# Weight loads moved into the sync queues of the norm and mixture stages, and attention that loads its own operand stacks

**Profiler page.** How to read it: one execution, slowest core, us unless ns; L and a number is a source line. 1 busy time by engine, 2 the same in 40 slices (tenths; PEclk the granted TensorE clock), 3 DMA queues, 4 the chain that set the end, 5 groups by cost and what they waited for, 6 DMA issues and landing times. The chain is left out here.

```text
span 3455.3 us, 48318 instructions
## 1 busy us (share of the span) xinstructions
PE 2492.4 (72%) x13164; PEld 1406.5 (41%) x13165; DVE 1824.6 (53%) x4471; ACT 1043.5 (30%) x1906; POOL 544.1 (16%) x495
## 2 busy tenths in 40 slices
PE   5588868767528387878799995744597368888697
PEld 3233335544315123333466673423365233333354
DVE  2477745532235378877455553896122436666442
ACT  3255542211012034444322211112132224544343
POOL 0000000140130234444100000332401300000111
PEclk9799988788759668787899997876699586998898
DMA  6322103022233311110000002000211251221000
GB/s 199 95 57 51 40 22 123 26 71 75 63 120 88 91 25 38 37 37 19 25 1 1 0 1 98 0 0 20 77 61 47 75 146 29 50 46 31 4 0 25
DMA packets 137642, 174.09 MB, mean 50 GB/s; under 512 B 20102, under 2 KB 120118, under 8 KB 136470
## 3 DMA queue, kind: packets, MB, share of 16 engines
q1 hardware_dynamic: 111702, 143.94, 14.8%
q0 software_dynamic: 13824, 16.93, 1.8%
q10 hardware_dynamic: 11968, 11.54, 1.0%
HBM read 108.21 MB, written 64.05 MB: 50 GB/s over the span
## 5 line engine op out<-in xcount | busy, mean ns | idle before, releaser
L1092 ACT ACTIVATE stage_E<-stage_S 128x513 f32<-128x513 f32 x800 | 470.6, 600 | 573.8 <-PE stage_S L931 294.2
L874 PE MATMUL stage_slot<-layer_KS,layer_QS 96*128 96x512 bf16 x768 | 351.7, 459 | 201.0 <-DVEq L950 80.2
L1004 DVE TENSOR_REDUCE stage_mx<-stage_slot 128x1 f32<-128x512 f32 x512 | 327.9, 686 | 66.2 <-PE stage_slot L874 61.2
L931 PE MATMUL stage_S<-layer_QS,layer_KS 104*128 104x257 bf16 (+1 forms) x1536 | 324.0, 303 | 18.5 <-ACT stage_E L1092 14.1
L844 PE MATMUL stage_AV<-stage_E,layer_VG 128*32 128x257 f32 (+1 forms) x3072 | 281.9, 456 | 14.8 <-ACT stage_E L1092 13.9
L2261 PE MATMUL stage_gu<-stage_xT,FW 128*128 128x342 f32 x816 | 255.4, 457 | 0.0
L874 PEld LDWEIGHTS stage_slot<-layer_KS,layer_QS 96*128 96x128 bf16 x768 | 79.7, 104 | 425.9 <-DVE stage_mx L1004 140.7
L1000 DVE CUSTOM_DVE_ANT_0 stage_scr<-stage_slot,stage_G 128x512 f32<-128x512 f32 x256 | 172.3, 687 | 58.9 <-PE stage_slot L874 34.9
L931 PEld LDWEIGHTS stage_S<-layer_QS,layer_KS 104*128 104x128 bf16 x1536 | 133.6, 104 | 153.8 <-issue 61.0
L2261 PEld LDWEIGHTS stage_gu<-stage_xT,FW 128*128 128x128 f32 x816 | 156.0, 193 | 68.6 <-issue 3.5
L301 PE MATMUL stage_tr<-ident,stage_ln_xn 114*128 114x114 f32 x144 | 33.1, 406 | 208.0 <-DVE stage_ln_xn L226 207.9
(11 more groups left out here) (300 smaller groups left out, 4009.1 us busy)
## 6 DMA issues: line engine op xcount, KB each, us to landing
layer_VG<-v_rows SPq DMA_DIRECT2D x48, 256.0 KB
stage_xs<-x_slots SPq DMA_DIRECT2D x44, 256.0 KB, 2.8
y_slots<-stage_ys ACTq DMA_DIRECT2D x44, 256.0 KB, 2.2
x_slots<-stage_zero SPq DMA_DIRECT2D x1, 10240.0 KB, 33.2
layer_QS<-q_parts SPq DMA_DIRECT2D x48, 192.4 KB
layer_KS<-k_parts SPq DMA_DIRECT2D x48, 192.4 KB
v_rows<-layer_vs SPq DMA_DIRECT2D x32, 228.0 KB
FW<-in_L_w SPq DMA_DIRECT2D x3, 2304.0 KB, 20.6
```

The lines of the kernel that those rows point to most:

```text
L874: e.matmul(ps[0:qn, :], QS[w1][0:R0, j, q0:q0 + qn], KS[w1][0:R0, j, K0:K0 + 512], start=True, stop=True).then_inc(slot_ready, 1)
L931: m = e.matmul(tile[0:cn, W0 + h0:W0 + h0 + hw], KS[w][0:R1, j, c0:c0 + cn], QS[w][0:R1, j, h0:h0 + hw], start=True, stop=True)
L1004: e.tensor_reduce(mx[0:qn, i, j, 0:1], ps[0:qn, :], AX.X, ALU.max).then_inc(slot_used, 1)
L1092: e.activation(E[(r * NC + c) % 2 * GH + j][0:cn, :], S2[(r * N2 + s) % 2][0:cn, W0:W0 + T], ACT.Exp, scale=HD ** -0.5).then_inc(e_ready, 1)
```

**Starting point.**

| quantity | value |
|---|---|
| time, median of 3 | 3442.72 us |
| profiled execution | 3457.1 us, span 3455.3 us, granted clock 0.833 |
| PE, DVE, ACT, POOL busy | 72%, 53%, 30%, 16% |
| DMA queue of SP, share of 16 engines | 14.8% |
| first DVE work of the norm stages with a feed-forward load stage ahead: idle before it | 15.99, 22.81 and 4.65 us |
| first DVE work of the three softmax attention stages, at | 132.19, 1172.01 and 2845.06 us |
| last store of v issued before them, at | 105.80, 1144.94 and 2817.14 us |
| norm stages last | about 20 us |

**Reference program.**

```
t = tok_attention(x) + class token                       # softmax attention, 16 heads of 16
h = t + linear_attention(norm(t));     h += moe(norm(h)) # 16 experts, top 2, and shared ones
h = h + softmax_attention(norm(h), rotary and ALiBi);  h += moe(norm(h)) # 16 experts, top 4, 1 shared
h = h + segment_attention(norm(h));    h += moe(norm(h)) # 8 experts, top 2, hidden 512
h = h + softmax_attention(norm(h), grouped k and v);   h += ternary_ffn(norm(h))
softmax_attention: softmax(q k^T / sqrt(16) + bias) v, over 513 keys, then an output projection
```

**Patch.** No stage is only a load any more. The feed-forward weights of the layers 1 to 3 (and the attention weights of the linear layer) are issued by the sync queue of `stage_norm`, the other attention weights by that of the mixture stages. `Stacks` is gone: QS, KS, VG, KL, VL, `hot` and `over_rows` belong to `stage_attn`, whose sync queue issues the first loads after the barrier that ends `stage_qkv`; `stage_qkv` now ends when its stores have landed. ScalarE's copies of `hot` into the four KS buffers, which stood at the head of `stage_qkv`, stand at the head of `stage_attn`. With ALiBi, the tables are asked for between stack 0 and stack 1.

```
-        def stage_norm():
+        def stage_norm(prefetch=()):
...
+                @block.sync
+                def _(e):
+                    for load in prefetch:
+                        load(e)
...
 # stage_qkv
                 @block.scalar
                 def _(e):
-                    e.wait_ge(hot_in, 32)
-                    r0, r1 = ks.R0, ks.R0 + ks.RA
-                    for w in range(ks.NW):
-                        e.activation(ks.KS[w][r0:r1, :, :], ks.hot[r0:r1, :, :].to_broadcast([ks.RA, GH, T]), ACT.Copy)
...
                     for r in range(2):
-                        e.wait_ge(parts_out[r], ks.parts_base + 2 * SLOT_DMA)
-                    ks.load_qk(e, 0, 0, 0)
-                    e.wait_ge(values_zero, ks.number + 1)
-                    e.wait_ge(values_out, ks.values_base + 16 * NV)
-                    ks.load_v(e, 0, 0)
-                    ks.load_qk(e, 0, 1, 1)
-                    ks.load_v(e, 0, 1)
-                    ks.load_qk(e, 1, 0, 2)
-                    ks.load_qk(e, 1, 1, 3)
...
+                        e.wait_ge(half[r], B * SLOT_DMA + 1)
+                    e.wait_ge(v_out, B * 16 * NV + 1)
 # stage_attn
                 @block.sync
                 def _(e):
+                    e.dma_start(hot[R0:R1, :, :], a["hot"][P - R0 - RA:P - R0]).then_inc(hot_ready, 16)
+                    e.dma_start(over_rows[:, :], a["over_rows"]).then_inc(hot_ready, 16)
...
+                    load_qk(0, 0, 0, 0)
                     if alibi:
                         e.dma_start(D1[:, :], a["alibi_q"]).then_inc(tables_in, 16)
...
+                    load_qk(1, 0, 1, 1)
+                    if over:
+                        e.wait_ge(own, 2)
+                    load_v(0, 0, 0)
+                    load_v(1, 0, 1)
+                    load_qk(2, 1, 0, 2)
+                    load_qk(3, 1, 1, 3)
...
                 @block.scalar
...
+                    e.wait_ge(hot_ready, 32)
+                    for w in range(NW):
+                        e.activation(KS[w][R0:R1, :, :], hot[R0:R1, :, :].to_broadcast([RA, GH, T]), ACT.Copy).then_inc(kh_ready, 1)
 # stage_moe and stage_moe_dense
                 @block.sync
                 def _(e):
+                    prefetch(e)
 # the order of stages
-        stage_load(prefetch_attn(2, "rope"))
-        stage_moe(0, NL0, 16, 2, 1, "probs")
-        stage_load(prefetch_ffn(1, "L1"))
-        stage_norm()
+        stage_moe(0, NL0, 16, 2, 1, "probs", prefetch_attn(2, "rope"))
+        stage_norm((prefetch_ffn(1, "L1"),))
```

More of the change, by code:

```diff
@@ L116, in build @@
         out_stored = sem("out_stored")
[L117 to L121, removed]
         tables_loaded = sem("tables_loaded")
@@ L304, in stage_norm, with stage_project @@
             st.close()
-        def stage_project(wcol, bcol, first_layer, prefetch):
+        def stage_project(wcol, bcol, first_layer):
             st = Stage()
@@ L374, in _ @@
                         e.wait_ge(cls_in, 16 * B)
-                        prefetch(e)
                 st.close()
[L377 to L444, removed]
@@ L447, in stage_qkv @@
-        def stage_qkv(layer, rope, ks):
+        def stage_qkv(layer, rope):
             st = Stage()
@@ L454, in stage_qkv @@
             rest = [st.sb(f"rest{r}", [P, T]) for r in range(2)]
-            if not ks.keep:
-                ks.own_parts(st.sb)
-            parts, vs = ks.parts, ks.vs
+            parts = [[st.sb(f"part{n}_{r}", [P, KB, T], BF16) for n in range(3)] for r in range(2)]
             xb = st.sb("xb", [P, KB, T])
+            vs = [st.sb(f"vs{c}", [TP, NH * VW]) for c in range(len(QCH))]
             pq = [st.psum(f"pq{r}", [P, 1024]) for r in range(2)]
@@ L471, in stage_qkv @@
             p3_ready = st.sem("p3_ready")
-            hot_in = st.sem("hot_in")
+            half = [st.sem(f"stack_out{r}") for r in range(2)]
             xb_ready = st.sem("xb_ready")
@@ L476, in stage_qkv @@
             v_used = st.sem("v_used")
+            v_out = st.sem("v_out")
             NV = len(QCH)
-            SLOT_DMA = ks.PART_DMA
+            SLOT_DMA = 16 * NPART
             ORDER = [("qk", 0), ("qk", 1), ("v", 0), ("qk", 2), ("v", 1), ("qk", 3)] + [("v", c) for c in range(2, NV)]
@@ L547, in _ @@
                             if m == 0:
-                                e.wait_ge(parts_out[qk], ks.parts_base + SLOT_DMA * b)
+                                e.wait_ge(half[qk], SLOT_DMA * b + 1)
                             e.activation(parts[qk][0][:, m, :], xf[r][:, :], ACT.Copy).then_inc(p1_ready, 1)
@@ L554, in _ @@
                 def _(e):
[L555 to L558, removed]
                     e.sem_inc(v_used, 2)
@@ L571, in _ @@
                                 if n == 0:
-                                    e.wait_ge(values_out, ks.values_base + 16 * NV * b)
+                                    e.wait_ge(v_out, 16 * NV * b + 1)
                                 e.tensor_tensor(vs[n][0:qn, :], pv[n % 2][0:qn, :], ROWS[0:qn, 0:512], ALU.add)\
@@ L606, in _ @@
                         e.dma_start(sin[:, :], a["sin"]).then_inc(tab_in, 16)
-                    hot, over_rows = ks.hot, ks.over_rows
-                    e.dma_start(hot[ks.R0:ks.R0 + ks.RA, :, :], a["hot"][P - ks.R0 - ks.RA:P - ks.R0]).then_inc(hot_in, 16)
-                    e.dma_start(over_rows[:, :], a["over_rows"]).then_inc(hot_in, 16)
+                    for r in range(2):
+                        e.sem_inc(half[r], 1)
+                    e.sem_inc(v_out, 1)
                     with e.Fori(0, B) as b:
@@ L618, in stack_out @@
                                 e.dma_start(dst[:, :, s].rearrange("m b p t -> b p m t")[b],
-                                            parts[qk][s][:, :, :]).then_inc(parts_out[qk], 16)
+                                            parts[qk][s][:, :, :]).then_inc(half[qk], 16)
                         for what, n in ORDER:
@@ L627, in _, with stage_attn @@
                                 e.dma_start(VD.rearrange("m b t c -> b t m c")[b, q0:q0 + qn],
-                                            vs[n][0:qn, :].rearrange("p (m c) -> p m c", m=KB)).then_inc(values_out, 16)
+                                            vs[n][0:qn, :].rearrange("p (m c) -> p m c", m=KB)).then_inc(v_out, 16)
                     for r in range(2):
-                        e.wait_ge(parts_out[r], ks.parts_base + 2 * SLOT_DMA)
-                    ks.load_qk(e, 0, 0, 0)
-                    e.wait_ge(values_zero, ks.number + 1)
-                    e.wait_ge(values_out, ks.values_base + 16 * NV)
-                    ks.load_v(e, 0, 0)
-                    ks.load_qk(e, 0, 1, 1)
-                    ks.load_v(e, 0, 1)
-                    ks.load_qk(e, 1, 0, 2)
-                    ks.load_qk(e, 1, 1, 3)
[L639 to L642, removed]
+                        e.wait_ge(half[r], B * SLOT_DMA + 1)
+                    e.wait_ge(v_out, B * 16 * NV + 1)
             st.close()
-        def stage_attn(k0, alibi, ks):
+        def stage_attn(k0, alibi):
             st = Stage()
@@ L655, in stage_attn @@
             nk = T - k0
-            KCH, over = ks.KCH, ks.over
+            KCH = [(c, min(P, T - c)) for c in range(k0, T, P)]
             NC = len(KCH)
+            over = KCH[-1][1] == 1
             N2 = (NC - over) * GH + over
@@ L675, in stage_attn @@
             OWN = 3
-            R0, RA, NW = ks.R0, ks.RA, ks.NW
+            R0 = NSLOT * HD
+            RA = 2 * GH
             R1 = R0 + RA
+            NW = 4
             MT = ((0, 2), (2, NQ))
-            QS, KS, VG, KL, VL = ks.QS, ks.KS, ks.VG, ks.KL, ks.VL
-            over_rows = ks.over_rows
+            QS = [st.sb(f"QS{w}", [P, GH, T], BF16) for w in range(NW)]
+            KS = [st.sb(f"KS{w}", [P, GH, T], BF16) for w in range(NW)]
+            VG = [st.sb(f"VG{r}", [P, NC - over, GH * VW]) for r in range(2)]
+            KL = [st.sb(f"KL{r}", [P, GH, VW], BF16) for r in range(2)]
+            VL = [st.sb(f"VL{r}", [P, GH * VW]) for r in range(2)]
             E = [st.sb(f"E{n}", [P, T]) for n in range(2 * GH)]
@@ L691, in stage_attn @@
             ML = st.sb("ML", [P, 2, GH])
+            over_rows = st.sb("over_rows", [P, GH + 1])
+            hot = st.sb("hot", [P, GH, 1])
             slot = [st.psum(f"slot{r}", [P, 512]) for r in range(2)]
@@ L708, in stage_attn @@
             C0 = QCH[-1][0]
+            loaded = [st.sem(f"loaded{w}") for w in range(NW)]
+            v_loaded = [st.sem(f"v_loaded{r}") for r in range(2)]
             slot_ready = st.sem("slot_ready")
@@ L717, in stage_attn @@
             m_ready = st.sem("m_ready")
+            hot_ready = st.sem("hot_ready")
+            kh_ready = st.sem("kh_ready")
             own = st.sem("own")
@@ L786, in _, with load_qk, load_v @@
                 def _(e):
+                    e.dma_start(hot[R0:R1, :, :], a["hot"][P - R0 - RA:P - R0]).then_inc(hot_ready, 16)
```

(126 more changed lines are left out.)

**After the run.** Faster: a run takes 2.4% less time than it did.

| | before | after |
|---|---|---|
| time, median (runs) | 3445.2 us (4) | 3366.12 us (4) |
| range of the runs | 3434.38 to 3458.68 | 3365.13 to 3368.75 |
| profiled execution's span | 3455.3 us | 3365.2 us |
| PE, DVE, ACT, POOL busy, us | 2492.4, 1824.6, 1043.5, 544.1 | 2481.9, 1823.3, 1047.5, 544.7 |
| granted clock | 0.833 | 0.843 |

The ratio is 0.9763, 95% interval [0.9727, 0.9798], which is 82 us, between 70 and 94; the medians differ by 79 us (the kernel before ran once more beside the changed one, which moved its median from 3442.72). The engines do the same work as before, so the gain is idle time that is gone.

What follows compares the result with a forecast made beforehand. The prediction took the touched seams to be bound by the sync queue's full descriptor queue, all engines waiting at a barrier. Terms 43 + 52 + 16 = 111 us, a little given back, gave 3336 us, 3310 to 3370 in 8 of 10 cases.

Steps and rivals of the forecast that it cites:

- the 4 us given back for colliding transfers: Deduction from the summed gain for transfers that collide, such as rotary tables queued behind the feed-forward weights: 4 us.
- Load stages: Weight issues move under norm stages of about 20 us: 14, 19, 3 us at feed-forward loads, some 2 at each attention load; 43 us.
- The feared collision with the rotary tables: Rotary tables queued behind the feed-forward weights would collide with their transfers; a little was given back for such cases.
- Heads of the q, k and v stages: ScalarE's four copies and their DMA wait no longer precede its first use of q: 8, 3 and 5 us, together 16 us.
- Heads of the attention stages: Attention starts after one stack instead of four: 13 us first layer, 24 us with ALiBi, 15 us last layer; 52 us.
- The end of the q, k and v stage: First q, k and v stage would end near 111.5 us, its last v store being issued from 105.80 us.
- The landing of stack 0: First attention's head: after an issue of about 4 us stack 0 lands, so PE starts near 119 us.
- The strongest way to a slower kernel: Attentions wait for all stacks, about 8 us more three times; weight transfers stretch norm stages; near 3465 us; slower: chance 0.01.

**Why the prediction was right, and where its sum was too large.**

**The main cause.** The kernel became 2.4% faster (3445.2 to 3366.1 us) because idle time at the seams between stages is gone: 46.6 us where all engines stood at a barrier while weights were issued, 16.6 us where ScalarE's copies stood ahead of the first q, and 21.7 us at the heads of attention, 85 us in all by the two traces. The gain has two halves. With the weight loads moved alone the kernel took 0.9865 of the time before; with only the attention side changed, 0.9889; the product is 0.9755, the whole change measured 0.9763.

The forecast, 3336 us with a range of 3310 to 3370, held with 4 us to spare at its upper end. Two of its three terms came true; the third was 30 us too large, and the 4 us given back for colliding transfers were not what covered it. The width of the range did.

**Load stages: right.** The forecast was 14, 19 and 3 us at the three feed-forward loads and 2 us at each attention load, 43 us in all. The idle time before DVE's first work fell by 14.6, 19.9 and 3.3 us at the three (15.99 to 1.39, 22.81 to 2.95, 4.65 to 1.39) and by 2.0, 2.1, 2.6 and 2.1 us at the attention loads, 46.6 us in all, and the loads moved alone gained 46 us with an interval of 31 to 62. The small issue behind the weights is still 12.72 and 16.89 us long, now under norm stages of about 20 us. The feared collision with the rotary tables did not show: DVE's first rotary row starts 4.35 us behind the table's issue (5.42 us before).

**Heads of the q, k and v stages: right.** Forecast 8, 3 and 5 us for taking ScalarE's four copies (7.31 us) and their wait out of the way. The first q store came 7.7 and 4.0 us sooner in the first two. In the last it came 8.1 us sooner, 3.3 of them the load stage's, which leaves 4.8. In attention the copies run under the wait for stack 0: in the first layer they end at 117.86 us, and PE starts at 122.88. In the rotary stage the 4.0 us were lost again: from its first store of q to its last of v it took 3.9 us longer than before. The kernel with only the attention side changed shows the same 3.9 us; with the weight loads moved alone it was 1.0 us, and in the kernel before with only its first stack loads moved to the head of attention 0.1. The second sequence began with eight products in 3.78 us where before they took 1.99. Why is not shown.

**Heads of the attention stages: the mechanism right, the term far too large.** The forecast was 13, 24 and 15 us, 52 in all. From the last store of v to attention's first useful row it took 26.65, 48.45 and 28.19 us before and 24.71, 32.70 and 24.16 us after: 1.9, 15.8 and 4.0 us gained, 22 in all. Most of it is the ALiBi stage, whose tables are now asked for behind one stack of operands and no longer behind four. Two sizes failed:

- *The end of the q, k and v stage.* It was put 5.7 us behind the issue of the last v stores. It came 10.4, 9.4 and 10.3 us behind, 13 us too late over the three stages, since the stage now waits until its stores have landed; SP waits there 18.1 us in three stages. Before, SP issued loads in that time. With the first loads at the head of attention but without that wait, attention's first issue stood 3.0 and 2.9 us behind the last v stores and PE started 5.7 and 6.0 us sooner.
- *The landing of stack 0.* 7.5 us were allowed from the stage's first issue to the first product, about 4 for the issue and so 3.5 for the landing; 14.35 and 13.85 us were measured. In the first layer the issue took 5.6 us of it, and from its end to the first product it took another 8.75. Of the excess of 6.9 and 6.4 us, 2.4 and 2.1 came from stack 1 and the value tiles, asked for while stack 0 was in flight: held back, they left 11.95 and 11.76 us. The remaining 4.4 us stay with the stack's own transfers; why they take so long was not taken apart. With ALiBi the table's first use came 23.3 us behind the stage's first issue where 18.4 were allowed.

That is 13 us for the late end of three stages, 13 us for the landing in the first and last layers and 5 us for it in the ALiBi stage, which covers the 30 missing. In the first and last layers the change has thus turned a wait for issues (25.00 us, ended by the barrier) into one for a DMA (24.04 us): the same idle time under another name.

The Trainium skill, page "DMA: Bandwidth & Descriptors", section "Anatomy of one DMA — SWDGE (gpsimd) path", puts the fixed cost of a DMA issued from GpSimd at about 2 us, most of it the receipt of the last write, with HBM the slowest target. The transfers here are issued from the sync queue, so 2 us for each of the two hand-overs, stores to DRAM and then the stack, is an estimate. No run here takes that fixed part by itself; the two took 10 and 14 us, and the page's figure alone would not have shown the error.

**The strongest way to a slower kernel did not come.** It had each attention wait for the whole backlog. PE waits for stack 0 alone: at 122.88 us it starts, while stacks 2 and 3 are asked for until 131.96 us.

**The slow products in the first mixture stage are not the change's doing.** In the first mixture stage's routing the same 108 products took 14.41 us before and 20.75 us after. The windows (us of the stretch; busy us with counts of PE, weight load, DVE, ACT, POOL; granted clock, DMA share, GB/s) of before,

```profile
673.00:688.00 15.00, 14.41 (x108) 14.34 (x108) 7.48 (x31) 7.09 (x14) 0.00 (x0) 0.73 0.01 2
```

of after,

```profile
653.00:674.00 21.00, 20.75 (x108) 20.67 (x108) 9.97 (x54) 7.09 (x14) 0.00 (x0) 0.50 0.00 1
```

and of the changed kernel with its load stages put back:

```profile
657.00:679.00 22.00, 20.74 (x108) 20.67 (x108) 10.92 (x56) 7.07 (x14) 0.00 (x0) 0.50 0.01 1
```

A granted clock of 0.50 is the lower of the two levels, 1.2 GHz. After was 20.3 us ahead of before when these products began and 17.1 us ahead at the next product behind them, so 3.2 us were lost. But the moved loads are not the reason: all five other kernels that were profiled show 20.7 us, also the two that keep their load stages, and only the profiled execution of before shows 14.41 us.

**What to carry to other kernels.**

A stage in which one queue issues and all others wait should be merged into a neighbour that does not need the data: this was worth 46 us of 3443 here (interval 31 to 62; 46.6 us of idle time in the trace), and such a stage costs as long as its issues block, even if nobody waits for the data. Moving a load from one side of a barrier to the other gains less than its issue time, because the consumer then waits for a full landing and the stage ahead waits for its stores; size both from where the data are used, not from the last issue. Ask first for the one transfer that the first instruction needs, and keep the wait for stores out of the barrier where the next stage reads older ones: in the kernel before with its loads at the head of attention this brought PE 5.7 and 6.0 us forward, and it was not tried in the changed kernel.

**What the runs showed of the hardware that was not expected.**

**Issuing can block for long.** Three transfers of 2 to 4 MB in the queue let the issue of an 8 or 16 KB one take 12.18 to 17.00 us, and four small value transfers behind two stacks, the ALiBi tables and a value tile took 4.39 us to issue, where four of them took 1.23 to 1.5 us at quieter moments. The changed kernel pays this as well; it only costs where others wait for the queue.

**A later transfer on the same queue slows an earlier one.** Holding back stack 1 and what follows it brought stack 0's first product forward by 2.4 and 2.1 us. The Trainium skill, page "DMA: Bandwidth & Descriptors", section "Queues, rings and completion order", has each engine take its descriptors in ring order but says that completion is not in order per issuing engine. From ring order alone one would expect no gain here; the measurement decides, and why it is 2 us stays open.

**Units of attention with the same work took 22 or 27 us, by the clock they were granted.** The last attention, where the change touches nothing after the head, repeats a unit of work whose start the load of a value tile marks. From the windows of the kernel before:

```profile
2914.00:2942.00 28.00, 24.62 (x166) 10.14 (x166) 15.94 (x35) 12.01 (x21) 0.00 (x0) 0.70 0.16 39
2942.00:2964.00 22.00, 18.30 (x168) 8.44 (x168) 15.55 (x35) 11.77 (x21) 0.00 (x0) 1.00 0.19 49
```

and of the changed kernel:

```profile
2830.00:2852.00 22.00, 18.16 (x167) 8.39 (x168) 15.57 (x35) 11.75 (x21) 0.00 (x0) 1.00 0.22 50
...
2879.00:2906.00 27.00, 24.45 (x164) 9.75 (x164) 15.94 (x35) 11.13 (x19) 0.00 (x0) 0.68 0.17 40
```

DVE and ACT do the same work in both kinds. Before, four of the thirteen units from 2887 us on were of the long kind, in the changed kernel three, and some others lay between. In the profiled executions of the two halves, the loads moved alone and the attention side alone, there was none. Each is worth 5.5 us. A few of them would make up the scatter of the kernel before (3428.55 to 3458.68 us over all its runs), and one of them most of the 6.6 us that the profiled pair differs by inside this attention; that it is so in other runs was not seen. The Trainium skill, page "TensorE: Matmul & The Clock Gate", section "What's actually happening", says that the array runs at one of two clock rates by how busy it has lately been; the traces show both rates, on the same code and work. What decides between them in a given unit was not tested.
